# Moving two of eight scan groups to the end of their own chunk, and new layouts for three weight tensors

### Which function is being tuned?

```python
xn = _layernorm(x, axis=-1)
# branch s
xz = einsum('bld,ed->ble', xn, in_proj_w)          # 1024 -> 2048
x, z = split(swapaxes(xz, 1, 2), 2, axis=1)        # 1024 channels each
x = silu(dwconv(x, conv_x_w)); z = silu(dwconv(z, conv_z_w))
dtr, Bm, Cm = split(x_proj(x), [64, 80], axis=-1)  # 16 states
delta = softplus(dt_proj(dtr) + dt_proj_b)
# per token: h = exp(delta*A)*h + (delta*x)*B ; y = sum_n h*C ; then y + D*x
s = einsum('bld,ed->ble', concat([y, z]), out_proj_w)
# branch g: 8 experts, top 2 gated, and a shared one, 1024 -> 512 -> 1024
g = silu(sum_e gate_e * (gelu(xn@W1_e)@W2_e) + gelu(xn@Ws1)@Ws2)
out = x + s * g
```

### What does the change do?

Both scans of groups 6 and 7 go from the next iteration to the end of their own, after `ffn_tail(i)` and before `xz_tail_save`, `prefetch(i + 1)` and `ln_stats(i + 1)`. Their `idents_phase` calls stay where they were. The blobs of `w_out`, `w_w1` and `w_w2` now have the contraction block ahead of the partition, so a load that took 4 KB in one piece for each partition takes two pieces of 2 KB (`w_out`, `w_w2`) or four of 1 KB (`w_w1`). Sizes and numbers of loads are the same.

```diff
-    din("w_out", (128, 16, 1024))
-    din("w_w1", (8, 128, 8, 512))
-    din("w_w2", (8, 128, 4, 1024))
+    din("w_out", (16, 128, 1024))
+    din("w_w1", (8, 8, 128, 512))
+    din("w_w2", (8, 4, 128, 1024))
...
-                    return eng.dma_start(out=dst, in_=blobs["blob_out"][:, kcp * 2:(kcp + 1) * 2, :])
+                    return eng.dma_start(out=dst, in_=blobs["blob_out"][kcp * 2:(kcp + 1) * 2, :, :].rearrange("kc p d -> p kc d"))
...
-                    return eng.dma_start(out=dst, in_=blobs["blob_w1"][e, :, kh * 4:(kh + 1) * 4, :])
+                    return eng.dma_start(out=dst, in_=blobs["blob_w1"][e, kh * 4:(kh + 1) * 4, :, :].rearrange("kc p h -> p kc h"))
...
-                    return eng.dma_start(out=dst, in_=blobs["blob_w2"][e, :, kh * 2:(kh + 1) * 2, :])
+                    return eng.dma_start(out=dst, in_=blobs["blob_w2"][e, kh * 2:(kh + 1) * 2, :, :].rearrange("kc p d -> p kc d"))
...
             if i < NCH:
                 ln_xn(i)
             if i >= 1:
-                scan_group(i - 1, GSPLIT)
                 out_proj_phase_a(i - 1)
                 out_proj_a_evac(i - 1, (6, 7, 4, 5, 0, 1, 2, 3))
             if i < NCH:
                 in_proj_phase(i, 0)
-            if i >= 1:
-                scan_group(i - 1, GSPLIT + 1)
-            if i < NCH:
                 conv_phase(i, 0)
             if i >= 1:
                 idents_phase(i - 1, GSPLIT, first=True)
...
             if i < NCH:
                 ffn_tail(i)
+                scan_group(i, GSPLIT)
+                scan_group(i, GSPLIT + 1)
                 xz_tail_save(i, 0)
                 xz_tail_save(i, 1)
                 if i + 1 < NCH:
                     prefetch(i + 1)
                     ln_stats(i + 1)
```

More of the change, by code:

```diff
@@ L156, in build_nc @@
     blobs["ge_dram"] = nc.dram_tensor("ge_dram", [8, 256], BF16, kind="Internal").ap()
-    for nm, shape in [("blob_in", (8, 128, 2048)), ("blob_out", (128, 16, 1024)),
-                      ("blob_w1", (8, 128, 8, 512)), ("blob_w2", (8, 128, 4, 1024)),
+    for nm, shape in [("blob_in", (8, 128, 2048)), ("blob_out", (16, 128, 1024)),
+                      ("blob_w1", (8, 8, 128, 512)), ("blob_w2", (8, 4, 128, 1024)),
                       ("blob_ws1", (8, 128, 512)), ("blob_ws2", (4, 128, 1024)),
@@ L1089, in host_prep @@
     d["w_in"] = np.ascontiguousarray(np.asarray(inputs["L0_attn_in_proj_w"], f).T).reshape(8, 128, 2048)
[L1090 to L1093, removed]
+    d["w_out"] = np.ascontiguousarray(np.asarray(inputs["L0_attn_out_proj_w"], f).T).reshape(16, 128, 1024)
+    d["w_w1"] = np.ascontiguousarray(W1.reshape(8, 8, 128, 512))
+    d["w_w2"] = np.ascontiguousarray(W2.reshape(8, 4, 128, 1024))
     d["w_ws1"] = np.ascontiguousarray(np.asarray(inputs["L0_ffn_Ws1"], f).reshape(8, 128, 512))
```

### What does the profiler show before the change?

How to read it: one execution, slowest core, us unless ns; L and a number is a source line. 1 busy time by engine, 2 the same in 40 slices (tenths; PEclk the granted TensorE clock), 3 DMA queues, 4 the chain that set the end, 5 groups by cost and what they waited for, 6 DMA issues and landing times.

```text
span 4697.3 us, 72627 instructions; the slowest of 8 cores (4665.4 to 4697.3 us)
## 1 busy us (share of the span) xinstructions
PE 2606.5 (55%) x17792; PEld 1936.2 (41%) x17792; DVE 2490.0 (53%) x3013; ACT 2122.1 (45%) x4233; POOL 267.1 (6%) x386
## 2 busy tenths in 40 slices
PE   2104656565665656566565656655565565656565
PEld 1103434353444435344444434444444444444343
DVE  0205364554846455484645548464564846455484
ACT  1204363544536354453635445363544636354452
POOL 0100010101001010100101010010101001010100
PEclk6557878777787778777777877777787787778777
DMA  7795333333333333333333333333333333333342
GB/s 111 111 108 139 118 122 109 126 108 119 122 119 122 109 126 112 117 124 116 120 110 122 113 118 122 120 120 109 122 113 117 122 121 119 111 124 115 113 123 89
DMA packets 182484, 549.90 MB, mean 117 GB/s; under 512 B 20457, under 2 KB 39018, under 8 KB 177074
## 3 DMA queue, kind: packets, MB, share of 16 engines
q1 hardware_dynamic: 172098, 473.49, 32.1%
q0 software_dynamic: 9968, 71.77, 8.2%
HBM read 557.31 MB, written 46.47 MB: 129 GB/s over the span
## 4 chain that ended last, share of the span: by engine, by line
PE 28%; DVE 23%; DMA 17%; ACT 15%; issue 9%; another core or an unknown queue 5%; POOL 2%; DVEq 1%; ACTq 0%; SPq 0%; POOLq 0%
PE P L259 27%; DVE h_b L827 16%; DMA sb_in<-blob_in 5%; DMA sb_w<-blob_w 5%; ACT scrb L914 3%; DVE dBx L810 3%; DMA sb_out<-blob_out 3%; ACT L914 2%; DMA x_f<-x_t 2%; ACT dA L817 2%; ACT xzh L580 2%; POOL delta L697 1%; PE P L526 1%; DMA bc_dram<-bcB 1%
## 5 line engine op out<-in xcount | busy, mean ns | idle before, releaser
L827 DVE TENSOR_TENSOR_SCAN h_b<-dA,carry,dBx 128x256 bf16<-128x256 f32 x1920 | 1446.2, 753 | 641.3 <-ACT dA L817 413.6
L817 ACT ACTIVATE dA<-delta,A_neg 128x256 f32<-128x256 f32 x2048 | 951.6, 505 | 705.1 <-DVE h_b L827 699.8
L259 PE MATMUL P<-xn_b,sb_w 128*128 128x256 bf16 x4096 | 658.1, 331 | 733.1 <-ACT scrb L914 589.5
L259 PEld LDWEIGHTS P<-xn_b,sb_w 128*128 128x128 bf16 x4096 | 465.2, 117 | 924.4 <-issue 796.5
L259 PE MATMUL P<-scrb,sb_w 128*128 128x256 bf16 x4096 | 494.5, 280 | 73.2 <-DMA sb_w<-blob_w 73.0
L259 PEld LDWEIGHTS P<-scrb,sb_w 128*128 128x128 bf16 x4096 | 407.9, 100 | 142.3 <-issue 85.7
L810 DVE TENSOR_TENSOR dBx<-u_b,Bb 128x4096 bf16<-128x4096 bf16 x128 | 294.2, 2299 | 247.6 <-DMA Bb<-bc_dram 183.4
L259 PE MATMUL P<-xn_b,sb_in 128*128 128x256 bf16 (+1 forms) x2176 | 296.3, 295 | 157.8 <-DMA sb_in<-blob_in 157.5
L914 ACT ACTIVATE scrb<-P,b1c 128x256 bf16<-128x256 f32 x512 | 243.6, 476 | 309.3 <-PE P L259 272.2
L259 PE MATMUL P<-xzh,sb_cd 128*128 128x256 bf16 x1024 | 205.0, 378 | 312.7 <-DMA sb_cd<-blob_cd 145.2
L924 DVE TENSOR_TENSOR scrb<-scrb,ge_all 128x1024 bf16<-128x1024 bf16 x128 | 88.4, 691 | 496.8 <-ACT scrb L914 275.0
(11 more groups left out here) (112 smaller groups left out, 2323.6 us busy)
## 6 DMA issues: line engine op xcount, KB each, us to landing
sb_w<-blob_w SPq DMA_DIRECT2D x512, 512.0 KB, 4.8
sb_in<-blob_in SPq DMA_DIRECT2D x256, 256.0 KB, 3.4
sb_out<-blob_out SPq DMA_DIRECT2D x128, 512.0 KB, 4.6
sb_cd<-blob_cd SPq DMA_DIRECT2D x128, 256.0 KB, 3.7
Bb<-bc_dram POOLq DMA_DIRECT2D x16, 1024.0 KB, 5.1
Cb<-bc_dram POOLq DMA_DIRECT2D x16, 1024.0 KB, 7.1
blob_w<-w_w POOLq DMA_DIRECT2D x2, 8192.0 KB, 123.3
out<-stage SPq DMA_DIRECT2D x32, 512.0 KB, 3.1
```

Of the source, the lines that this page charges most:

```text
L259: return eng.matmul(out_ap, lhsT, rhs, start=first, stop=last, skip_group_check=True)
L817: return eng.activation(sb["dA"][:, slot * 256:(slot + 1) * 256], sb["delta"][:, g * 256:(g + 1) * 256], AF.Exp, scale=sb["A_neg"][:, g * ...
L827: return eng.tensor_tensor_scan(sb["h_b"][:, nn * 256:(nn + 1) * 256], sb["dA"][:, sl * 256:(sl + 1) * 256], apv(sb["dBx"], dko + nn * 256 ...
```

### How fast was the old version?

| what | before |
|---|---|
| time, median of 2 runs | 4695.46 us (4694.54 to 4696.39) |
| the profiled execution's own time | 4698.98 us |
| its span (slowest core, core 6) | 4697.3 us |
| busy PE / DVE / ACT / POOL | 55% / 53% / 45% / 6% of the span |
| chain that ended last | PE 28%, DVE 23%, DMA 17%, ACT 15%, issue 9% |
| scan instruction (L827, x1920) | 753 ns |
| exponential (L817, x2048) | 505 ns |
| ACT table load (L914, x80) | 1283 ns |
| DMA `sb_w<-blob_w`, 512 KB, x512 | 4.8 us to landing |
| DMA `sb_out<-blob_out`, 512 KB, x128 | 4.6 us to landing |
| DMA `sb_in<-blob_in`, 256 KB, x256 | 3.4 us to landing |
| DMA `ge_all<-ge_dram`, 512 KB, x16 | 4.0 us to landing |

### What happened to the run time?

Run time went up by 9.5%.

| | before | after |
|---|---|---|
| time, median | 4698.76 us (10 runs) | 5146.71 us (11 runs) |
| ratio of the times | 1 | 1.0953, 95% interval 1.0913 to 1.0992 |
| span, mean of 8 cores, profiled execution | 4681.1 us | 5127.7 us |
| granted TensorE clock, mean of 8 cores | 0.763 | 0.735 |

The kernel became 448 us slower. Lines of the page of the kernel after: the span, the busy time of each engine, and two groups of instructions whose last column is the idle time of the engine just before them.

What follows compares the result with a forecast made beforehand. It took the chain between chunks (FFN tail, layer norm, projections, convolution, gate, delta) as the bound: 36.7 - 3.7 + 1 = 34 us at 15 boundaries, 510 us; 4695 + 510 - 12 = 5193, forecast 5195 us, range 5130 to 5250.

Steps and rivals of the forecast that it cites:

- the term that carries the sum: Ahead of the layer norm's cast on VectorE: two scan groups with their products move the chain by 36.7 us a boundary.
- what comes back behind the layer norm: At the gate's first VectorE operation some 3 us, at the convolution's evictions about 0.7 us earlier, each boundary.
- smaller pieces in the weight loads: In the weight loads with the new layouts: smaller pieces cost little, put at 1 us a chunk.
- the end: After the last chunk: output projection runs beside both scans, the 13.8 us wait before the second group goes; -12 us.
- the 510 of the sum: All boundaries between chunks: 34 us at each of 15, 510 us added.
- The way to no loss that was named: Behind the layer norm: scans and their 13.8 us wait bind, moving returns its cost; about 4690 us; chance 0.02 within 2%.
- The clock as a rival: Rival for moving one group: fixed stage-opening cost, including matmuls at lower clock after TensorE idles; over 5050 us, no chance given.

### Why was the prediction right?

**The main cause.** Each of 15 boundaries between chunks has a stretch in which TensorE has no work of its own: behind the last matmuls of one chunk (the FFN tail) comes the layer norm of the next, whose first step is a cast on VectorE. The change put 35 us of scan work on VectorE ahead of that cast. At one boundary TensorE then sits idle for 43.9 us, before for 6.99 us. On the mean the cast stands 43.0 us after the table load that precedes the tail's evictions instead of 6.2, and a chunk takes 304.5 us instead of 273.8. With the call order changed and the weights laid out as before, the kernel takes 5180.91 us: the move alone makes the loss. With one scan group moved instead of two the cast stands at 24.3 us and the kernel takes 4947.85 us, with two 5146.71. With both scans in a row but behind the normalization it takes 4689.49 us, and 4608.06 us once a small copy no longer waits behind them. The work is the same in all of them; what costs is its place ahead of the layer norm.

**Right: the term that carries the sum.** The prediction added evictions, table load, first exponential, two groups of scans with their products, and came to 36.7 us at a boundary. Measured: 36.8 us on the mean. The durations of scans (753 ns), products (2286 ns) and exponentials (505 ns) are the same in the means of both kernels, so rows of before could be laid end to end. One thing it left unsaid: in the kernel before, the cast waited neither for the scans nor for the tail but for the load of its input `x_f`, which landed 6.1 us after the table load of the tail's evictions; VectorE was idle for 14.1 us ahead of the cast (means of the inner chunks). After the change the load lands at 5.6 us, far ahead of the cast.

**Right in kind, too small: what comes back behind the layer norm.** The prediction took 3 us at the gate and 0.7 at the convolution's evictions, as VectorE and ScalarE are free of the scan there. Measured: 2.3 us at the gate and 0.6 behind it, and 1.8 us ahead of the convolution's evictions, 4.7 us in all against 3.7. It had no term for the layer norm itself, whose steps became 1.7 us shorter: ScalarE made the squares while the scans ran, and the table load of 1.28 us ahead of the logarithm, 15 times in the kernel before, is absent after. The scans' exponentials had left the table that the logarithm needs. The load did not vanish: those ahead of exponentials rose from 65 to 80, and each kernel has 225 in all. The prediction counted it among the costs at the scans and did not take it off here.

**Wrong in sign: smaller pieces in the weight loads.** The prediction put +1 us a chunk on them, and reasoned from a load of 512 KB (`ge_all`) that, it said, lands in 4.0 us in pieces of 512 bytes. The profile of before speaks against that reading: 16 such loads would be 16384 packets, and the whole queue that carries them (q0) has 9968. So that the pieces cost little was a guess that held. Loads of expert weights in pieces of 1 and 2 KB landed after 4.3 us in the changed kernel, before in 4.8 in pieces of 4 KB, and the matmuls of the second expert product waited 52.0 us for them instead of 73.0. With the new layouts alone the kernel takes 4688.48 us, ratio 0.9956 (0.9926 to 0.9986), and a chunk 0.3 us less. The stretch with the last experts is 1.3 to 1.5 us shorter and the output projection's about 0.6 longer. The Trainium skill, "DMA: Bandwidth & Descriptors", section "Specifications", gives 512 B as the least size of a transfer at line rate. By that rule the change would cost nothing here, and the trace agrees that pieces of 1 KB lose nothing to pieces of 4 KB: the loads of the first expert product, in pieces of 1 KB, took 4.2 us, before in 4 KB 4.6 us. Why they land sooner was not shown. The loads of the output projection, in 2 KB instead of 4, did not: 4.7 us after, 4.6 before.

**Too large: the end.** The prediction took off 12 us after the last chunk, because no layer norm follows there and the output projection can run beside the scans. From the table load of the last chunk's tail to the end of the kernel it took 73.9 us before and 65.9 after, 8.0 us less.

**Together.** The prediction had 34 us at a boundary and 5195 us. A boundary measured 30.7 us on three cores, 3.3 less than 34, and 30.2 over all eight. Of the 3.3 the layer norm is 1.7, the rest of the give-back 1.0, and 0.6 is left for the loads and the remaining steps, which made +0.4 together instead of +1. By the 30.2 us, 15 boundaries come to 57 us less than the 510 of the sum; against that stand the end, 4 us too large, and the part ahead of the first boundary, 3 us longer than before. 5146.71 us lies 48 us under the forecast.

**The way to no loss that was named** was that the scans and their 13.8 us wait, and not the prelude, bound the stage, so that moving them would pay for itself. The move gave back 4.7 us of 36.8. With scan 7 left in its old place and only group 6 moved, its wait for ScalarE was 32.49 us at the boundary read, and the gate still came 7.9 us behind the convolution's table load, before 7.8: that wait was slack, in which TensorE did the projections.

**The clock as a rival.** The granted clock fell from 0.763 to 0.735 on the mean of the cores. At one boundary of the changed kernel it was 0.53 while TensorE idled (2643 to 2686 us), close to its lower level of 1.2 GHz, and 0.75, between the two levels of 1.2 and 2.4 GHz, during the output projection that followed (2698 to 2723), where one chunk of the kernel before had 0.82 (2181 to 2203). But the step from the normalization to the output projection's evictions grew by only 1.0 us, and by 0.6 with the new layouts alone. In the kernel with the scans moved and the old layouts TensorE was busy for 2607.1 us, before for 2606.5 (slowest cores), at a clock of 0.737 against 0.763 on the mean of the cores. So the lower mean is mostly idle time counted in, and in this stretch the clock costs at most about half a microsecond a chunk.

### What carries over to other kernels?

Before moving work on one engine, find the point in that engine's queue that the next stage's first step waits behind: work in front of it costs its full duration once per iteration, the same work behind it can be nearly free. The price can then be read by laying the measured durations end to end from the moment the operands are ready, and it should be paired with a search for small operations (a copy of 0.2 us here) that would end up behind the moved block. What the block's absence gives back further on is no more than the time for which something there waited on it: here 4.7 us, though 35 us of work had gone.

### What was not expected?

- A copy of 0.20 us decided some 65 to 80 us (4.3 us in each of 15 chunks, 81 us between the medians): with it behind the two scans the kernel took 4689.49 us, ahead of them 4608.06 us (ratios 0.9973 and 0.9815 to the kernel before).
- Expert loads of 512 KB took 4.3 to 4.4 us to land in pieces of 1 and 2 KB, in five kernels, and 4.7 to 4.8 us in pieces of 4 KB, in two. The instruction that issues one took 360 ns instead of 320 on the queue.
- A table load can change its place with other work: the one ahead of the layer norm's logarithm was there 15 times before and not once after, while 15 more stood ahead of the scans' exponentials. The count stayed at 225.
